# Sixteen-head attention in a twelve-layer kernel: first loads, start and last unit of a layer, and the row maximum done another way

### What does this kernel compute?

```python
def xattn(text_hidden, vision_tokens, vision_mask, Wq, Wk, Wv, Wo):
    # 16 heads of 128, 8 key/value heads, B=2, T_text=128, vision_tokens 2 x 2048 x 128
    q = (text_hidden @ Wq).reshape(B, T_text, 16, 128).transpose(0, 2, 1, 3)
    k = (vision_tokens @ Wk).reshape(B, 2048, 8, 128).transpose(0, 2, 1, 3)
    v = (vision_tokens @ Wv).reshape(B, 2048, 8, 128).transpose(0, 2, 1, 3)
    k = jnp.repeat(k, 2, axis=1); v = jnp.repeat(v, 2, axis=1)
    scores = jnp.einsum('bhtd,bhsd->bhts', q, k) / scale
    scores = jnp.where(vision_mask[:, None, None, :], scores, -jnp.inf)
    attn = jnp.nan_to_num(jax.nn.softmax(scores, axis=-1), nan=0.0)
    out = jnp.einsum('bhts,bhsd->bhtd', attn, v).transpose(0, 2, 1, 3)
    return out.reshape(B, T_text, 2048) @ Wo
x = x + xattn(_layernorm(x), ctx_1024, mask, Wq, Wk, Wv, Wo)
```

### Which lines change?

The mask and the first two groups of weights of an attention layer are loaded among the loads that the layer before issues; the mask lies in the arena where the probabilities come later. The row maximum is a minimum of negated scores, and the second half takes the first half's result as its start, which removes the common maximum. The product of reciprocal and row factor moves from VectorE to ScalarE. At the start of a layer ScalarE computes one exponential of a constant, TensorE gets nine filler matmuls, and the second group's projections come after the scores of the first units. The last unit's probabilities are transposed by TensorE into the score banks and copied by ScalarE and VectorE, not transposed by DMA.

```diff
+def load_first_heads(k, sp, slot, name):
+
+    sem = (k.g.w_loaded0, k.g.w_loaded1)[slot]
+    for j in range(2):
+        sp.dma_start(k.arena[slot][:, j * GW:(j + 1) * GW], k.dram[f"{name}_w"][j]).then_inc(sem, 16)
+    sp.dma_start(k.arena[slot][:, MASK_AT:MASK_AT + B * CTX // 4].bitcast(U8), k.dram["mask"].partition_broadcast(P))\
+        .then_inc(sem, 16)
+    k.w_count[slot] += 48
...
+MASK_AT = 2 * GW + 2 * CTX
 XS = float(1.0 / np.sqrt(np.float32(HD)))
...
-        mask8 = sm[:, 0, 0:B * CTX // 4].bitcast(U8).rearrange("p (b k) -> p b k", b=B)
+        mask8 = k.arena[slot][:, MASK_AT:MASK_AT + B * CTX // 4].bitcast(U8).rearrange("p (b k) -> p b k", b=B)
...
-                sp.dma_start(mask8.rearrange("p b k -> p (b k)"),
-                             k.dram["mask"].partition_broadcast(P)).then_inc(s.mask_in, 16)
-                for j in range(2):
-                    sp.dma_start(w[:, j, 0:640], wdram[j, :, 0:640]).then_inc(wq_sem[j], 16)
-                for j in range(2):
-                    sp.dma_start(w[:, j, 640:GW], wdram[j, :, 640:GW]).then_inc(wv_sem[j], 16)
                 stage_loads(sp)
...
-                        turn_high(i, u, early)
-                        turn_low(i, u, early)
+                        if not (final and u == UNITS - 1):
+                            turn_high(i, u, early)
+                            turn_low(i, u, early)
...
                 def q_project(i, j, first):
-                    pe.wait_ge(wq_sem[j], 16 * i + 16)
-                    if not first:
-
+                    if first:
+                        wait_weights(k, pe, slot, loaded)
+                    else:
+                        pe.wait_ge(wq_sem[j], 16 * i)
+                    if not (first and j == 0):
                         pe.wait_ge(s.qk_ready, 2 * i + j)
...
+                def turn_last(part):
+
+                    done = (s.p_high, s.p_low)[part]
+                    for half in range(2):
+                        pe.wait_ge(done, 2 * XH * B - 1 + half)
+                        for t in range(KT // 2):
+                            at = (half * KT // 2 + t) * P
+                            last = nc.tensor.transpose(TURNED[2 * part + half][:, t, :],
+                                                       pp[:, 1, part, at:at + P], k.identh[:])
+                        last.then_inc(s.last_psum, 1)
...
+                def mix_last(part):
+
+                    for half in range(2):
+                        if part:
+                            pe.wait_ge((s.last_lo0, s.last_lo1)[half], 1)
+                        else:
+                            pe.wait_ge(s.last_hi, half + 1)
+                        for kt in range(half * KT // 2, (half + 1) * KT // 2):
+                            for cp in range(2 - part):
+                                last = nc.tensor.matmul(O[1][:, P:2 * P], k.ctx[:, cp, KT + kt, :], pt[:, 1, part, kt, :],
+                                                        start=(kt == 0 and cp == 0 and part == 0),
+                                                        stop=(kt == KT - 1 and part == 1), skip_group_check=True)
+                    last.then_inc((s.mixed_hi, s.mixed_lo)[part], 1)
...
+                        if final and u == UNITS - 1:
+                            tail_out(*mixed)
+                            break
...
-                            tail_values(*head)
+                            tail_values(*head, first)
+                        if final and u == UNITS - 2:
+                            turn_last(0)
                         mix_low(i, u)
...
                 q_project(0, 0, True)
+                keep_busy(k, 1, 2)
                 qk_project(0, 0)
+                keep_busy(k, 1, 7)
                 scores(0, 0, True)
-                q_project(0, 1, False)
+                scores(0, 1, False)
+                q_project(0, 1, True)
+                scores(0, 2, False)
                 qk_project(0, 1)
-                scores(0, 1, False)
-                scores(0, 2, False)
                 iterations(pe, body)
-                tail_values(LASTI, BODY - 1)
+                turn_last(1)
+                mix_last(0)
+                mix_last(1)
+                tail_values(LASTI, BODY - 1, False)
                 tail_out(LASTI, BODY - 1)
...
+                nc.scalar.activation(unused[:], k.zero[:], ACT.Exp, bias=k.zero[:])
...
                 def probs(i, u):
-                    act.wait_ge(s.m_ready, UNITS * i + u + 1)
-                    nc.scalar.activation(sm[:, u % 2, :], sm[:, u % 2, :], ACT.Exp, bias=nm[:, u % 2:u % 2 + 1],
-                                         scale=XS / QUP, accum_out=rs[:, u % 2:u % 2 + 1]).then_inc(s.p_ready, 1)
+                    act.wait_ge(s.s_read1, UNITS * i + u + 1)
+                    nc.scalar.activation(sm[:, u % 2, :], sm[:, u % 2, :], ACT.Exp, bias=mx[:, u % 2, 1:2],
+                                         scale=-1.0, accum_out=rs[:, u % 2:u % 2 + 1]).then_inc(s.p_ready, 1)
+
+                def weight(i, u):
+                    act.wait_ge(s.r_raw, UNITS * i + u + 1)
+                    nc.scalar.mul(rr[:, u % 2:u % 2 + 1], raw[:, u % 2:u % 2 + 1], anyone[:, u % 2:u % 2 + 1])\
+                        .then_inc(s.r_ready, 1)
...
                         if ahead:
+                            weight(*ahead)
                             p_high(*ahead, 0, False)
...
+                def last_copy(part, half):
+                    act.wait_ge(s.last_psum, 2 * part + half + 1)
+                    act.wait_ge((s.mixed_hi, s.mixed_lo)[part], XH * B - 2)
+                    nc.scalar.copy(pt[:, 1, part, half * KT // 2:(half + 1) * KT // 2, :], TURNED[2 * part + half])\
+                        .then_inc((s.last_hi, s.last_lo1)[part], 1)
+
                 q_copy(0, 0)
                 qk_high(0, 0)
-                q_copy(0, 1)
-                qk_high(0, 1)
+                act.wait_ge(s.mask_ready, 3)
                 for u in range(2):
                     probs(0, u)
+                    if u:
+                        qk_high(0, 1)
+                    weight(0, u)
                     p_high(0, u, 0, True)
                     p_high(0, u, 1, True)
+                    if u == 0:
+                        q_copy(0, 1)
                 iterations(act, body)
+                last_copy(0, 0)
+                last_copy(0, 1)
+                last_copy(1, 1)
                 mixed_copy(LASTI, BODY - 1)
                 values_copy(LASTI, BODY - 1, False)
...
-                dve.wait_ge(s.mask_in, 16)
...
+                    if half:
+                        dve.wait_ge(s.s_read0, UNITS * i + u + 1)
                     nc.vector.memset(tick[:, half:half + 1], 0.0)
                     nc.vector.tensor_tensor_reduce(
                         sm[:, u % 2, half * 1024:(half + 1) * 1024],
                         ps[:, 2 * half:2 * half + 2, :].rearrange("p a n -> p (a n)"),
-                        bias[:, b, half * 1024:(half + 1) * 1024], 1.0, -3.0e38, ALU.add, ALU.max,
+                        bias[:, b, half * 1024:(half + 1) * 1024], -XS / QUP,
+                        mx[:, u % 2, 0:1] if half else 3.0e38, ALU.add, ALU.min,
                         mx[:, u % 2, half:half + 1]).then_inc(s_read[half], 1)
-
-                def maximum(i, u):
-                    dve.wait_ge(s.s_read0, UNITS * i + u + 1)
-                    dve.wait_ge(s.s_read1, UNITS * i + u + 1)
-                    nc.vector.tensor_scalar(nm[:, u % 2:u % 2 + 1], mx[:, u % 2, 0:1], mx[:, u % 2, 1:2],
-                                            -XS / QUP, ALU.max, ALU.mult).then_inc(s.m_ready, 1)
                 def invert(i, u):
                     dve.wait_ge(s.p_ready, UNITS * i + u + 1)
                     nc.vector.reciprocal(raw[:, u % 2:u % 2 + 1], rs[:, u % 2:u % 2 + 1]).then_inc(s.r_raw, 1)
-                    dve.wait_ge(s.r_raw, UNITS * i + u + 1)
-                    nc.vector.tensor_scalar(rr[:, u % 2:u % 2 + 1], raw[:, u % 2:u % 2 + 1],
-                                            anyone[:, u % 2:u % 2 + 1], None, ALU.mult).then_inc(s.r_ready, 1)
...
-                            maximum(*after)
...
                 for u in range(2):
                     maxima(0, u, 0, True)
                     maxima(0, u, 1, True)
-                    maximum(0, u)
-                    if u == 0:
-                        q_low(0, 1)
                 invert(0, 0)
                 p_low(0, 0, 0, True)
                 p_low(0, 0, 1, True)
                 maxima(0, 2, 0, False)
                 maxima(0, 2, 1, False)
-                maximum(0, 2)
                 invert(0, 1)
+                q_low(0, 1)
                 p_low(0, 1, 0, True)
                 p_low(0, 1, 1, True)
...
+                dve.wait_ge(s.last_psum, 3)
+                dve.wait_ge(s.mixed_lo, XH * B - 2)
+                nc.vector.tensor_copy(pt[:, 1, 1, 0:KT // 2, :], TURNED[2]).then_inc(s.last_lo0, 1)
...
```

(19 more changed lines are left out.)

### Where does the old version spend its time?

The page is one execution under the profiler, slowest core; times in us unless marked ns, Lnnn a source line. Parts: engine busy times, 40 slices in busy tenths (PEclk is TensorE's granted clock), DMA queues, the critical chain, the costliest instruction groups (busy, mean ns, idle before and its releaser), DMA issues. The chain is left out here.

```text
span 1490.3 us, 25550 instructions
## 1 busy us (share of the span) xinstructions
PE 1245.0 (84%) x9826; PEld 848.0 (57%) x9830; DVE 1152.9 (77%) x2264; ACT 863.1 (58%) x1123; POOL 304.6 (20%) x235
## 2 busy tenths in 40 slices
PE   3899998555887898868879999977896999998787
PEld 1577776442334555546556766644683766766444
DVE  5788886488788999839478998945896899897563
ACT  3777675522566777723166766734693666665423
POOL 0000000100141110000005245320460165155020
PEclk9999999877899999978999999999899999999889
DMA  6799998102006999982269998941453899878500
GB/s 237 137 174 184 194 160 161 51 13 86 1 1 116 186 200 189 200 175 53 101 115 199 186 181 161 178 115 49 145 169 132 166 171 170 174 150 160 107 0 7
DMA packets 561640, 199.54 MB, mean 134 GB/s; under 512 B 547200, under 2 KB 547584, under 8 KB 560256
## 3 DMA queue, kind: packets, MB, share of 16 engines
q1 hardware_dynamic: 561536, 198.15, 66.0%
HBM read 60.48 MB, written 0.26 MB: 41 GB/s over the span
## 5 line engine op out<-in xcount | busy, mean ns | idle before, releaser
L596 DVE SCALAR_TENSOR_TENSOR arena<-L_xattn_sm,L_xattn_rr,arena 128x1024 f16<-128x1024 f32 x192 | 274.8, 1472 | 11.0 <-ACT arena L495 10.9
L570 DVE CUSTOM_DVE_ANT_0 L_xattn_sm<-ps,L_xattn_bias 128x1024 f32<-128x1024 f32 x192 | 231.1, 1221 | 61.7 <-issue 58.6
L399 PE MATMUL ps<-ctxT,L_xattn_qk 128*128 128x512 f16 x1152 | 269.5, 384 | 9.0 <-DVE L_xattn_qk L557 8.7
L495 ACT ACTIVATE arena<-L_xattn_sm,L_xattn_rr 128x1024 f16<-128x1024 f32 x192 | 210.0, 1141 | 111.9 <-DVE L_xattn_rr L587 111.0
L485 ACT ACTIVATE L_xattn_sm<-L_xattn_sm,L_xattn_nm 128x2048 f32<-128x2048 f32 x96 | 192.3, 2003 | 77.8 <-DVE L_xattn_nm L579 76.8
L411 PE MATMUL ps<-arena,ctx 128*128 128x128 f16 x3072 | 195.1, 224 | 29.9 <-DMA arena<-arena 29.8
L411 PEld LDWEIGHTS ps<-arena,ctx 128*128 128x128 f16 x3072 | 182.9, 100 | 45.9 <-DMA arena<-arena 34.2
L399 PEld LDWEIGHTS ps<-ctxT,L_xattn_qk 128*128 128x128 f16 x1152 | 112.4, 99 | 139.6 <-DVE L_xattn_qk L557 11.1
L421 PEld LDWEIGHTS ps<-arena,ctx 128*128 128x128 f16 x1536 | 93.4, 98 | 22.2 <-DMA arena<-arena 4.9
L421 PE MATMUL ps<-arena,ctx 128*128 128x128 f16 x1536 | 101.5, 219 | 3.0 <-DMA arena<-arena 2.9
L2110 PE MATMUL ps<-arena 128*128 128x512 f16 x384 | 92.4, 392 | 0.0
(11 more groups left out here) (527 smaller groups left out, 2085.3 us busy)
## 6 DMA issues: line engine op xcount, KB each, us to landing
arena<-in_L_xattn_w SPq DMA_DIRECT2D x48, 320.0 KB, 4.1
L_ffn_ring<-in_L_ffn_experts SPq DMA_DIRECT2D x34, 384.0 KB, 3.5
arena<-in_L_ffn_experts SPq DMA_DIRECT2D x8, 768.0 KB, 8.7
arena<-arena SPq DMA_TRANSPOSE x199, 4.5
arena<-in_L_ffn_codes SPq DMA_DIRECT2D x1, 3072.0 KB, 10.8
arena<-in_L_ffn_scales SPq DMA_DIRECT2D x8, 384.0 KB, 22.9
arena<-in_L_attn_w SPq DMA_DIRECT2D x1, 2163.0 KB, 10.9
arena<-in_ctxT SPq DMA_DIRECT2D x1, 2048.0 KB, 7.6
```

Of the source, the lines that this page charges most:

```text
L399: last = nc.tensor.matmul(ps[:, at, :], qk[:, h // 2, qp, h % 2, b * P:(b + 1) * P], k.ctxT[:, cp, b, at * 512:(at + 1) * 512], start=(a = ...
L495: nc.scalar.mul(pp[:, u % 2, 0, at], sm[:, u % 2, at], rr[:, u % 2:u % 2 + 1]).then_inc(s.p_high, 1)
L570: nc.vector.tensor_tensor_reduce(sm[:, u % 2, half * 1024:(half + 1) * 1024], ps[:, 2 * half:2 * half + 2, :].rearrange("p a n -> p (a n)" ...
L596: nc.vector.scalar_tensor_tensor(pp[:, u % 2, 1, at], sm[:, u % 2, at], rr[:, u % 2:u % 2 + 1], pp[:, u % 2, 0, at], ALU.mult, ALU.subtrac ...
```

### How long did it take before?

| what | value |
|---|---|
| median of 3 runs | 1492.8 us (1486.83 to 1496.61) |
| profiled execution | 1492.12 us, span 1490.3 us |
| PE, VectorE, ScalarE, GpSimd busy | 84%, 77%, 58%, 20% of the span |
| granted TensorE clock, mean | 0.937 |
| scores matmul (L399), 1152 of them | 384 ns each |
| mask, copy and maximum of half a unit (L570), 192 | 1221 ns each |
| low part of the queries (L557) | 0.69 us each |
| common maximum (L579), 96 | 0.21 us each |
| product of reciprocal and row factor (L587) | 0.21 us each |
| exponential of a unit (L485), 96 | 2003 ns each |
| high part, half a unit (L495), 192 | 1141 ns each |
| low part, half a unit (L596), 192 | 1472 ns each |

### Faster or slower?

Change in run time: -1.6%.

The changed kernel took 1469.39 us, the median of 4 runs (1467.78 to 1475.35), against 1494.7 us for the kernel before in the same comparison (1486.83 to 1499.56): a ratio of 0.9836, 95% interval 0.9809 to 0.9863, or 25.3 us less. The profiled execution took 1467.78 us with a span of 1466.0 us; that of before took 1492.12 us.

A forecast was written before the change was run, and what follows sets the result against it. TensorE was taken to set the pace mid-layer, with VectorE and GpSimd sharing the limit in the third, and single-unit chains the ends. 3 x (6.5 + 1.5) + 6 = 30 us, less 2 us, gave 1464.8, say 1465 us, range 1452 to 1477.

The forecast's parts named there:

- the start of the three attention layers: Start of each attention layer, where one unit's chain runs alone: 6.5 us saved per layer, three layers.
- the wait on the mask: Layer start: VectorE idles 1.88 us for the mask, and only this goes, not the 2.29 and 4.41 us of computing after it.
- its chain: Layer start, mask work's end to first exponential: low part, half the scores, two reductions, hand-overs, about 5.3 us instead of 10.7.
- the 0.8 us taken off: Layer start: 6.5 us taken instead of 7.3, as the added filler matmuls may sit before the scores.
- The middle: Units between a layer's ends: almost nothing in the first layer; 0.2 us in about half of 64 units elsewhere, some 6 us.
- The step that failed: Layer end: last unit's parts, turned by TensorE, arrive earlier, less 32 small transposes and copies: 1.5 us saved per layer.
- The 2 us for the earlier loads: Layers issuing the loads early: 1.8 MB shares the queue with other layers' weights, costing 2 us.
- The strongest rival of the forecast: Early loads delay another load over 10 us; 96 units lengthen by 0.25 us, 24 us: 1497 us. No separate chance given.

### Why was the prediction right, and where a term was wrong?

The forecast was 1465 us in a range of 1452 to 1477; 1469.4 us was measured. Its sum was 30 us of gain at the starts, middles and ends of the three layers, less 2 us for earlier loads; 25.3 us came. Below, a layer starts where VectorE begins its LayerNorm; the first and last reciprocal are those of VectorE, one per unit, which follow the row sum of a unit's exponential. Figures by layer come from one profiled execution of each kernel.

**The main cause is the start of the three attention layers.** With the new start alone, and the chain of each unit and the last unit as before, the kernel was 19.1 us faster than before (ratio 0.9876, 0.9848 to 0.9904), out of 25.3 us for the whole change. From a layer's start to its first reciprocal it took 22.55, 24.52 and 23.90 us before and 17.06 us in each layer after. The forecast gave 6.5 us per layer, 19.5 us; measured were 19.8 us in the changed kernel's trace and 17.8 in that of the new start alone, where the first reciprocal of layer 0 came 1.6 us later. The first mixing moved with the first reciprocal, from 29.83, 31.71 and 31.13 us after the layer's start to 24.3 or 24.4.

Within the start, the order is the larger part. With the old order put back (the second group's projections ahead of the second unit's scores, and neither filler matmuls nor the early exponential of a constant) the kernel lost 13.4 us of its gain, and its first reciprocals came 11.3 us later in sum. ScalarE had the second group's two copies and a table load of 1.28 us ahead of the first exponential, which then began 4.0 us after its input was there in layer 9. The kernel before had the same in its way, as its timeline of layer 9 shows:

```profile
1137.06 4.24 PE L399 MATMUL ps<-ctxT,L_xattn_qk 128*128 128x512 f16 x12 [2.91 <-DVE L_xattn_qk L557]
...
1142.68 0.21 DVE L579 TENSOR_SCALAR L_xattn_nm<-L_xattn_mx 128x1 f32<-128x1 f32 x1
1143.06 0.58 ACT L475 COPY L_xattn_qT<-ps 128x512 f32<-128x512 f32 x1 [8.28 <-PE ps L381]
...
1144.86 0.60 ACT L479 ACTIVATE L_xattn_qk<-ps 128x512 f16<-128x512 f32 x1 [1.22 <-PE ps L388]
1145.48 1.28 ACT L485 ACT_TABLE_LOAD   x1
...
1148.93 0.15 DVE L585 RECIPROCAL L_xattn_raw<-L_xattn_rs 128x1 f32<-128x1 f32 x1
```

The common maximum is there at 1142.9 us and the exponential starts at 1146.77. The Trainium skill, ScalarE: Activation LUTs, section What ACT_TABLE_LOAD costs, gives about 1283 ns for the load, and this trace agrees; it adds a drain of about 1380 ns, which isn't seen here: in the kernel with the old order the load began 0.01 us after the copy before it ended, and the exponential 0.02 us after the load. With the loads put back to the layer's start the kernel lost 6.1 us, in runs that spread by 11 us, and the first reciprocals came 2.0 to 2.4 us later, close to the forecast of 1.88 us for the wait on the mask.

The forecast took 7.3 us for the start from its chain, and then only 6.5, as the filler matmuls might stand before the scores. The first figure was right in layer 9 for the exponential: from the end of the mask work it started 5.3 us later in place of 10.7, as forecast, and 7.4 us earlier after the layer's start. The reason for the 0.8 us taken off was wrong. Without the fillers the first scores of layers 6 and 9 started at the same 10.05 us, since they wait for the low part of the queries, which VectorE makes behind its work on the mask (2.29 and 4.41 us) and ends 0.6 us after the last filler. What was lost instead lies behind the exponential: the first reciprocal began 0.6 to 0.7 us after the row sum was read in every kernel with the new order, and 0.1 us after it before, because VectorE does the second unit's reductions ahead of it, and they now end after the exponential does. So 8.0 and 7.4 us at the exponential of layers 6 and 9 became 7.5 and 6.8 at the reciprocal. That 6.5 us came so near is in part luck.

The clock gave something too. Before, the first 12 score matmuls took 4.45 us in layer 6 and 4.24 us in layer 9, at a granted clock of 0.62 and 0.64 in the mean, after TensorE had been idle for 2.90 and 2.91 us; in the changed kernel and all six variants of it they ran as in layer 0, where 12 of them took 2.76 us at 1.00. That is 1.7 and 1.5 us, and it explains why layer 0 gained 5.5 us and the other two 7.5 and 6.8. The fillers are not needed for it: without them TensorE idled 2.20 us and the scores still ran at the full clock. The wait alone doesn't settle it, as layer 0 kept the full clock before after one of 2.85 us. The Trainium skill, TensorE: Matmul & The Clock Gate, Part 1, says that the granted clock is either 1.2 or 2.4 GHz by how busy TensorE has been; means of 0.62 and 0.64 lie between the two levels, 0.50 and 1.00 of full speed, as the clock changed within the stretch.

**The middle was right.** The forecast put TensorE as the limit in layer 0 and gave nothing there, and 0.2 us for half of the units in the two layers where VectorE and GpSimd also prepare expert weights, 6 us. From first to last reciprocal layer 0 went from 200.82 to 200.55 us, layer 6 from 212.11 to 209.47 and layer 9 from 214.92 to 211.25, 6.6 us together. With the separate maximum and the product put back on VectorE the kernel lost 5.5 us, which its times alone don't set apart from noise, and layer 0 took 200.66 us. Over the traces of all eight kernels the new chain is 3.9 us shorter in layer 6 and 3.8 in layer 9 in the mean, without overlap, and layer 0 is the same with both. So two instructions of 0.21 us less on VectorE in each of the 32 units are worth nothing where TensorE is busy for 147 of 150 us.

**The step that failed is the last unit**, for which 1.5 us per layer were forecast, 4.5 us in all. From the last reciprocal to the next layer it took 48.1 us in sum before and 47.8 after, a gain of 0.3 (1.1 in the mean of all kernels of either kind), and with the last unit put back to DMA transposes alone the kernel took 1469.86 us against 1469.39. The forecast rested on one wait of 0.80 us for DMA ahead of the last high mixing, and got 1.5 us without a sum. The saving itself exists, though smaller, 1.1 us: from the high mixing of the last but one unit to the copy behind the last mixing it took 10.4 us in the mean in the nine layer ends of the three kernels that transpose it by DMA, and 9.3 us in the fifteen ends of the five that turn it on TensorE; it is 8.76 to 8.94 us in eleven of these. Two things take it back. The high mixing of the last but one unit, still fed by DMA, began on average 1.6 us after the last reciprocal in the former and 2.5 us in the latter; its transposes landed 4.3 to 4.6 us after their issue in some ends and 5.4 to 6.2 us in others. And after such a wait of 2.03 to 3.07 us the same matmuls took 3.1 to 3.6 us in four of the fifteen ends, as in layer 0 of the changed kernel, with 3.50 us in place of 1.96. The forecast looked at the wait ahead of the last unit and not at the one ahead of the unit before it. Why those transposes land later isn't settled. Only in layer 6 does it go with the change: there they landed after 4.3 to 4.5 us in the three kernels that transpose the last unit by DMA, and after 5.4 to 6.2 us in the five others. In layer 0 they landed late (5.9 and 6.0 us) in two kernels that transpose it by DMA as well, and in time (4.6 us) in one of the others.

**The 2 us for the earlier loads** were not seen: the layers in which they are now issued went from 59.1 to 59.8 us (layer 5) and from 91.3 to 90.8 us (layer 8). The 2.4 us by which the rest of the execution grew are as large as the spread of layer 3 from one profile to the next (269.6 to 274.6 us), so they can't be told from it. With the loads put back to the layer's own start, layers 5 and 8 took 59.6 and 90.8 us, the same. The strongest rival of the forecast, a late expert or context load and 0.25 us more for each of 96 units, didn't come: the middles got shorter by 6.6 us.

### What carries over to other kernels?

In a pipeline of many units, cost the start and the end by the chain of a single unit, and the middle by its busiest engine: a saving of 5.5 to 7.5 us ahead of the first unit reached the end whole, while VectorE instructions saved in the middle were worth nothing under a full TensorE, and about 4 us per layer where VectorE was nearly as busy. Look at the start for work of the second group, table loads and loads that stand in an engine's order ahead of the first unit without being needed by it. When a late transfer is replaced, look also at the transfer one unit earlier: here its wait grew by 0.9 us in the mean, nearly what the replacement saved.

### What did the runs show of the hardware?

Waits of 2 to 3 us of TensorE were followed by the low clock in some cases and not in others, and their length doesn't tell which. After 2.10, 2.13, 2.19 and 2.39 us of waiting 32 mixing matmuls took 1.96 us, after 2.37 and 2.40 us they took 3.52 and 3.50, after 2.72 us again 1.96, and after 2.03 us 3.08. The granted clock was 0.53 in the mean over the 3.52 us, and 1.00 after the wait of 2.72 us. The wait of 2.72 us in a row of the timeline, from the kernel with the loads at the layer's start, end of layer 9:

```profile
1344.20 1.96 PE L423 MATMUL ps<-arena,ctx 128*128 128x128 f16 x32 [2.72 <-DMA arena<-arena]
```

The two small instructions that moved are not equal in price: the product of two 128x1 columns took 0.21 us on VectorE and 0.29 us on ScalarE (28.1 us over 96 of them), and ScalarE had idled for 87.4 us in all just ahead of it, waiting for the reciprocal. From the first reciprocal of layer 9 to the high part behind it, it was 0.52 us in place of 0.44. The second reduction, which now takes its start from the first one's result, took 1283 ns in place of 1220:

```profile
L636 DVE CUSTOM_DVE_ANT_0 L_xattn_sm<-ps,L_xattn_bias 128x1024 f32<-128x1024 f32 x96 | 117.1, 1220 | 69.2 <-issue 68.9
L636 DVE CUSTOM_DVE_ANT_0 L_xattn_sm<-ps,L_xattn_bias,L_xattn_mx 128x1024 f32<-128x1024 f32 x96 | 123.2, 1283 | 0.8 <-DVE L_xattn_mx L636 0.5
...
L535 ACT ACTIVATE L_xattn_rr<-L_xattn_raw,L_xattn_anyone 128x1 f32<-128x1 f32 x96 | 28.1, 293 | 87.4 <-DVE L_xattn_raw L646 86.6
```

These are groups of the changed kernel's page (busy us, mean ns of one, idle before and what ended it).
